# When the next images' norm scales are made: phases 3 and 4 in place of 5 and 0

## What was changed

`norm_in_phase`, which told every engine which norm a phase makes and applies, is split in two. The input norms are made (moments, group mean, variance, root, scale and shift) in phases 3 and 4 of the body before and applied in phases 5 and 0 as before. Each pair has its own rows for scale and shift, so that a scale can lie until it is used. Norms of leaving images stay in phases 1 and 2, and the norm of team 1 of the first body stays in its phase 0.

```diff
-    gn = sb("gn", [128, 10, TEAM])
+    gn = sb("gn", [128, 14, TEAM])
...
-    def norm_in_phase(i, k, before, after):
+    def norm_made(i, k, before):
+
+        if k in (3, 4) and i < BODIES - 1:
+            return (4 * i + k - 1, "in", k - 3)
+        if k == 0 and not before:
+            return (1, "in", 1)
+        if k in (1, 2) and before:
+            return (4 * i - 1 + k, "out", k - 1)
+        return None
+
+    def norm_applied(i, k, before, after):
 
         if k == PHASES - 1:
             return (4 * i + 2, "in", 0) if after else None
...
+    def norm_place(kind, pair):
+
+        return (10 + 2 * pair, 11 + 2 * pair) if kind == "in" else (9, 7)
...
         def slot(i, k, before, after):
-            norm = norm_in_phase(i, k, before, after)
+            norm = norm_made(i, k, before)
             P = i * PHASES + k
...
     def norm_apply(act, n, kind, pair):
         act.wait_ge(gn_scale, n + 1)
+        scale, shifted_by = norm_place(kind, pair)
...
-            o = nc.scalar.activation(dst, src, ACT.Identity, scale=gn[:, 9, a:a + 1], bias=gn[:, 7, a:a + 1])
+            o = nc.scalar.activation(dst, src, ACT.Identity, scale=gn[:, scale, a:a + 1], bias=gn[:, shifted_by, a:a + 1])
...
-            norm = norm_in_phase(i, k, before, after)
+            made, applied = norm_made(i, k, before), norm_applied(i, k, before, after)
...
-            if norm:
-                group_root(act, norm[0])
+            if made:
+                group_root(act, made[0])
...
-            if norm:
-                norm_apply(act, *norm)
+            if applied:
+                norm_apply(act, *applied)
...
-    def norm_scale(dve, n):
+    def norm_scale(dve, n, kind="out", pair=0):
+        scale, shifted_by = norm_place(kind, pair)
         dve.wait_ge(gn_rs, n + 1)
 
-        for src_r, dst_r in ((5, 8), (8, 9)):
+        for src_r, dst_r in ((5, 8), (8, scale)):
...
-        nc.vector.scalar_tensor_tensor(gn[:, 7, :], gn[:, 0, :], -1.0, gn[:, 9, :],
+        nc.vector.scalar_tensor_tensor(gn[:, shifted_by, :], gn[:, 0, :], -1.0, gn[:, scale, :],
...
-            norm = norm_in_phase(i, k, before, after)
+            norm = norm_made(i, k, before)
             if norm:
                 number, kind, pair = norm
-                body = i + 1 if k == PHASES - 1 else i
+                body = i + 1 if k in (3, 4) else i
                 src = fresh[pair] if kind == "in" else x1[pair]
 
-                free = {5: (x_out, 2 * i), 0: (x_norm, 2 * i + 1), 1: (x_norm, 2 * i + 2), 2: (x_out, 2 * i - 1)}[k]
+                free = {0: None, 1: (x_out, 2 * i - 2), 2: (x_out, 2 * i - 1), 3: (x_norm, 2 * i + 1), 4: (x_norm, 2 * i + 2)}[k]
...
             if norm:
-                norm_scale(dve, number)
+                norm_scale(dve, number, kind, pair)
```

More of the change, by code:

```diff
@@ L871, in norm_first @@
         norm_variance(dve, 0)
-        norm_scale(dve, 0)
+        norm_scale(dve, 0, "in", 0)
         for a in team:
```

## What the kernel has to compute

```python
def _gn(v, G=32, eps=1e-05):
    g = v.reshape(B_, H_, W_, G, C_ // G)
    m = jnp.mean(g, axis=(1, 2, 4), keepdims=True)
    s = jnp.var(g, axis=(1, 2, 4), keepdims=True)
    return ((g - m) / jnp.sqrt(s + eps)).reshape(v.shape)

# x: 32 images of 32 x 32 pixels x 64 channels
# _L0_conv_ref: three steps; each makes attention scores of x, a softmax over the
# pixels, routing weights of four experts, and one 3x3 convolution with the mixed weights
x = x + _L0_conv_ref(_gn(x), ...)
# _L1_conv_ref: two Mamba passes (over rows, then over columns) on every image
x = x + _L1_conv_ref(_gn(x), ...)
```

## The kernel as it stood

| what | value |
|---|---|
| time, median of 3 | 3884.75 us (3884.1 to 3887.78) |
| the profiled execution's own time | 3886.65 us |
| its span | 3884.5 us |
| granted TensorE clock, mean | 0.994 |
| PE busy | 3609.6 us (93%) |
| DVE busy | 3698.2 us (95%) |
| ACT busy | 3031.5 us (78%) |
| POOL busy | 3264.2 us (84%) |

### Its profile

How to read it: one execution, slowest core, us unless ns; L and a number is a source line. 1 busy time by engine, 2 the same in 40 slices (tenths; PEclk the granted TensorE clock), 3 DMA queues, 4 the chain that set the end, 5 groups by cost and what they waited for, 6 DMA issues and landing times. The chain is left out here.

```text
span 3884.5 us, 36761 instructions
## 1 busy us (share of the span) xinstructions
PE 3609.6 (93%) x9740; PEld 1388.3 (36%) x9740; DVE 3698.2 (95%) x3395; ACT 3031.5 (78%) x4614; POOL 3264.2 (84%) x1542
## 2 busy tenths in 40 slices
PE   6999998999999999999999999999999999999998
PEld 2232222333333333333333333333333333333333
DVE  6878777999999999999999999999999999999998
ACT  5677776788888888888888888888888888888885
POOL 2222223999999999999999999999999999999998
PEclk8999999999999999999999999999999999999999
DMA  4242335999889899989999989989999998999986
GB/s 115 55 123 55 111 112 177 363 349 346 344 345 355 345 348 347 350 348 346 347 354 351 351 349 348 347 347 345 356 351 350 348 349 346 345 348 354 353 339 251
DMA packets 203137, 1181.22 MB, mean 304 GB/s; under 512 B 30929, under 2 KB 31729, under 8 KB 68785
## 3 DMA queue, kind: packets, MB, share of 16 engines
q1 hardware_dynamic: 200128, 1177.64, 80.3%
q10 hardware_dynamic: 2800, 1.23, 0.1%
HBM read 1144.03 MB, written 34.73 MB: 303 GB/s over the span
## 5 line engine op out<-in xcount | busy, mean ns | idle before, releaser
L1565 POOL TENSOR_TENSOR read<-state,bc_all 128x1024 f32<-128x1024 f32 x1024 | 2395.8, 2363 | 108.1 <-DVE state L1629 105.2
L1629 DVE TENSOR_TENSOR_SCAN state<-decays,p_drive 128x1024 f32<-128x1024 f32 x1024 | 2289.0, 2273 | 18.6 <-ACT p_drive L1464 4.8
L1334 PE MATMUL p_y<-read,ident 128*128 128x512 f32 x4096 | 1955.7, 604 | 16.0 <-POOL read L1565 8.8
L1456 ACT ACTIVATE decays<-dt,wa 128x496 f32<-128x496 f32 x2048 | 1336.9, 702 | 75.2 <-DVE state L1629 72.7
L1334 PEld LDWEIGHTS p_y<-read,ident 128*128 128x128 f32 x4096 | 739.5, 190 | 1053.4 <-issue 774.2
L1616 DVE TENSOR_TENSOR p_drive<-bc_all,p_dtx 128x1024 f32<-128x1024 f32 x768 | 908.6, 1213 | 0.0
L1582 POOL TENSOR_TENSOR pool_drive<-dtx,bc_all 128x1024 f32<-128x1024 f32 x256 | 603.7, 2358 | 3.7 <-DMA bc_all<-bc_scratch 3.7
L1464 ACT COPY p_drive<-pool_drive 128x1024 f32<-128x1024 f32 x256 | 260.8, 1019 | 415.0 <-DVE state L1629 415.0
L785 POOL TENSOR_TENSOR pad<-map_all,xc 128x512 f32<-128x512 f32 x96 | 130.5, 1391 | 484.1 <-DMA map_all<-map_scratch 484.1
L566 PE MATMUL p_conv<-pad,wm 128*64 128x512 f32 x1152 | 268.7, 601 | 23.9 <-issue 23.8
L1330 PE MATMUL p_y<-xconv,d_diag 128*128 128x512 f32 x256 | 143.9, 644 | 156.6 <-DVE gated L1639 156.6
(11 more groups left out here) (163 smaller groups left out, 3067.9 us busy)
## 6 DMA issues: line engine op xcount, KB each, us to landing
bc_all<-bc_scratch SPq DMA_DIRECT2D x1024, 1024.0 KB, 6.9
map_all<-map_scratch SPq DMA_DIRECT2D x48, 512.0 KB, 5.8
norm_rows<-xn SPq DMA_DIRECT2D x32, 280.0 KB, 6.1
norm_in<-norm_rows SPq DMA_DIRECT2D x64, 140.0 KB, 7.8
norm_in<-norm_rows SPq DMA_DIRECT2D x64, 139.8 KB, 7.9
fresh<-in_x SPq DMA_DIRECT2D x32, 256.0 KB, 6.7
x<-in_x SPq DMA_DIRECT2D x32, 256.0 KB, 3.4
mid_x<-x SPq DMA_DIRECT2D x32, 256.0 KB, 6.6
```

The lines of the kernel that those rows point to most:

```text
L1334: nc.tensor.matmul(p_y[:], ident[:], read[:, s % DEEP, :], start=False, stop=(s == N - 1)).then_inc(y_added, 1)
L1456: nc.scalar.activation(decays[:, s % DEEP, :].rearrange("p (q t) -> p q t", t=SIDE)[:, :, 1:], dt[b][:, :, 1:], ACT.Exp, scale=wa[m][:, s: ...
L1565: nc.gpsimd.tensor_tensor(read[:, s % DEEP:s % DEEP + 2, :], state[:, s % DEEP:s % DEEP + 2, :], bc_all[s // CHUNK][:, :, 1, :], ALU.mult) ...
L1629: nc.vector.tensor_tensor_scan(state[:, at:at + 2, :].rearrange("p s n -> p (s n)"), decays[:, at:at + 2, :].rearrange("p s n -> p (s n)") ...
```

## Expected

TensorE's busy 22.5 to 24.1 us was taken as each phase's floor, VectorE's program order as setting the long phases 5 and 0. Three joins x (2.5 + 1.7) = 12.6 us less gave 3872 us, range 3867.5 to 3877.5.

## Timing with the edit

Change in run time: -0.29%.

The changed kernel took 3874.41 us (median of 8 runs, 3871.19 to 3878.55), the kernel before 3885.51 us (8 runs, 3884.1 to 3888.81): 11.1 us less, a ratio of 0.9971 with a 95% interval of 0.9961 to 0.9982. The profiled execution has a span of 3875.8 us against 3884.5 us.

What follows compares the result with a forecast made beforehand.

Steps and rivals of the forecast that it cites:

- Which phases win, and how much: First stage, three joins of bodies: each phase 5 falls by 2.5 us, each phase 0 by 1.7 us on average, to about 24.4 us.
- The moved work costs nothing in phases 3 and 4: Phases 3 and 4: moved norm work costs next to nothing, as VectorE was idle 6.94 us ahead of phase 4's maximum.
- the prediction's own counter-case: Small operations in phases 3 and 4 lengthen each of six phases by 2 us, joins gain little: about 3893 us.
- VectorE's order sets the long phases: Phases 5 and 0: VectorE, busy 23.9 to 25.2 us including the residual, sets their length by its program order.
- ScalarE's apply waits for the scale: Phase 5: the apply's 1.97 us wait for VectorE's scale goes, and TensorE's 1.38 us wait, from the same delay, should too.
- The second stage starts earlier by as much: Second stage: it only starts earlier, by as much as the first stage's joins win, 12.6 us.

## Looking back

### Why the prediction was right, and where a step of it was not

The prediction was 3872 us (3867.5 to 3877.5), 12.6 us less than before; measured were 3874.41 us, 11.1 us less. The main cause is that the norms' small VectorE operations left the two phases where bodies meet, so that VectorE's mixed weights no longer collide with GpSimd's padding and VectorE no longer comes late for the maximum of the attention scores: the six phases 5 and 0 at the joins fell from 158.05 to 142.72 us in sum. With nine idle operations of the scale's kind put back alone at the old place, 1.75 us each time, they took 155.0 us and the kernel 3886.38 us (one run). That the time came so near the forecast is in part luck: the gain in the phases was set too low, and what was lost behind it was set at nothing, and the two errors offset each other.

- **Which phases win, and how much.** The prediction had 2.5 us for each phase 5 and 1.7 us for each phase 0, down to 24.4 us, which it took from phases that were not delayed. Measured were 2.9 and 2.2 us, down to 23.8 us. The term was too small by 2.7 us over the six. What was mis-sized is the length that they fall to: with 24.4 us for each, the six windows of 158.05 us could have won 11.65 us only. Why they end below the phases that were never delayed is not shown.
- **The moved work costs nothing in phases 3 and 4.** This held: their windows took 24.4 to 24.8 us, before 24.15 to 24.8 us, with the one exception of 27.36 us that a second trace of the same kernel did not show (24.28 us). The moments of phase 3's norm fall into the window of phase 2, which did not grow either (at most 24.60 us, before 24.95 us). So the prediction's own counter-case, 2 us more in each of these phases, did not come. VectorE's idle time ahead of phase 4's maximum took the work up, 6.94 us before and 2.66 us after.
- **VectorE's order sets the long phases.** This held, but not all of its operations counted alike. Idle operations of the moments' kind, 2.9 us ahead of the maxima that open phases 5 and 0, left the six windows at 142.9 us; the scale's kind, 1.75 us ahead of the mixed weights, brought them to 155.0 us.
- **ScalarE's apply waits for the scale.** The prediction counted the wait of 1.97 us ahead of the apply, and TensorE's wait of 1.38 us behind it, as part of what is won. This step failed. Both waits went, but putting the scale itself back, so that the apply waited 1.97 us again, gave 154.2 us for the six windows, and putting back operations on which nothing depends gave 155.0 us. The apply's wait was a sign of VectorE's lateness and not a cost of its own. TensorE's wait did not come from it either: with the idle operations, where the apply started at once, TensorE waited 1.38 us again, behind a ScalarE that had waited for VectorE's lengthened weights (0.99 us for the last of them).
- **What the prediction did not see.** Before, the last two operations on the mixed weights took 3.73 us beside GpSimd's padding in phase 5, after 1.68 us, and the longest of all operations of that line of the program fell from 1907 to 885 ns (in the last phase of the stage, which the change does not touch, the weight operations of the two lines ahead of it still reach 1.9 us in both kernels). The padding fell from 6.19 to 4.98 us. The page of the Trainium skill "SBUF — State Buffer", section "Who interferes with whom", says that a VectorE instruction with two inputs in SBUF contends with a GpSimd instruction that reads SBUF, that this contention is an exclusive lock, and that the order of issue decides which of the two is blocked. This case's traces agree: in a kernel with nine idle small operations behind the weights, two of them, with both inputs in SBUF and issued beside a padding instruction, took 1.11 and 1.19 us in place of 0.16 us, and the residual, which has one input in PSUM, took its usual 0.7 us each. A third small operation, with one tensor as input, took 1.21 us there as well.
- **The second stage starts earlier by as much.** This step failed in part: the prediction set at nothing what can be lost behind the six windows. About 3 us of their 15.3 us were lost to delays in other windows of the first stage. In the second trace the six windows had won 14.2 us and about 2 us were lost in that way, so that the stage's last maximum came 12.3 us earlier in both. At the start of the second stage another 3 to 4 us were given back: the distance between the starts of GpSimd's second and third product of step and input (`dtx`) was 26.8 us before and 30.9 and 30.8 us in the two traces after; from there to the last one the two kernels are alike (3137.3 and 3137.0 us). In that stretch GpSimd waited 3.94 us for a transfer from memory (`bc_all`) in place of 2.44 us, and then 2.46 us for VectorE's state, for which it had not waited before. The cause was not isolated: the kernels of the experiments had 26.9 to 30.1 us there. The spans of the two traces are 8.7 and 9.1 us shorter than that of the one trace of the kernel before; the medians of eight runs differ by 11.1 us, and one trace of the kernel before cannot say where the remaining 2 us lie.

GpSimd's timeline in that stretch, the kernel before and then the changed kernel:

```profile
681.00 2.36 POOL L1582 TENSOR_TENSOR pool_drive<-dtx,bc_all 128x1024 f32<-128x1024 f32 x1 [2.44 <-DMA bc_all<-bc_scratch]
```

```profile
670.63 2.35 POOL L1595 TENSOR_TENSOR pool_drive<-dtx,bc_all 128x1024 f32<-128x1024 f32 x1 [3.94 <-DMA bc_all<-bc_scratch]
```

### What to carry to other kernels

Where one engine's program is full in some phases and waits in others, move what can be made ahead into the waits, and judge the gain by the phase that it leaves: here 1.75 us of small operations, in a phase without slack, cost up to 4.35 us when they were put back. Look at which instructions of VectorE and GpSimd run side by side, and compare the duration of the same instruction in other phases; an operation that is longer in one phase alone points at a collision, as it did here, and the order of the work can avoid it. Test a suspected wait by putting back both the work itself and idle work of the same length: if both cost the same, the dependency was not the cause.

### What the runs showed of the hardware that was not expected

Here a chain of nine very small VectorE operations beside GpSimd's padding was lengthened more than two large ones, 1.75 to 4.75 us against 1.68 to 3.73 us: three operations of 0.16 us took 1.11, 1.19 and 1.21 us beside paddings of 1.25 us each, one for each padding. The same nine operations cost about as much behind the weights (six windows 156.8 us) as ahead of them, where they pushed the weights into the padding (155.0 us). Statistics over 512 elements, with one input in SBUF, took 2.47 us for four images both beside the padding (the changed kernel at 340.23 us, padding from 338.24 to 343.54 us) and behind it (the kernel with the chain behind the weights at 349.06 us, padding over at 347.75 us).
